# A two-layer transformer block kernel: the start-up transfers, the dummy products and the order of a few single steps

**Trace summary.** The page is one execution under the profiler, slowest core; times in us unless marked ns, Lnnn a source line. Parts: engine busy times, 40 slices in busy tenths (PEclk is TensorE's granted clock), DMA queues, the critical chain, the costliest instruction groups (busy, mean ns, idle before and its releaser), DMA issues.

```text
span 192.2 us, 5041 instructions; the slowest of 8 cores (190.8 to 192.2 us)
## 1 busy us (share of the span) xinstructions
PE 186.2 (97%) x1637; PEld 166.2 (86%) x1637; DVE 151.4 (79%) x536; ACT 132.3 (69%) x424; POOL 81.1 (42%) x122
## 2 busy tenths in 40 slices
PE   6999999999999989999999999999999999999994
PEld 6888897897968988999999988788799697999994
DVE  0369878879998795789999898897499889478681
ACT  3289999999987934024799867799986672853320
POOL 5104776688971862110028265737912780010000
PEclk9999999999999999999999999999999999999999
DMA  5903094370000000000000000000000000000010
GB/s 142 209 31 107 18 334 105 131 232 6 0 2 3 0 0 5 0 3 0 0 3 2 5 0 0 3 0 0 3 2 3 2 0 3 0 3 0 2 30 28
DMA packets 2617, 6.82 MB, mean 35 GB/s; under 512 B 416, under 2 KB 928, under 8 KB 2464
## 3 DMA queue, kind: packets, MB, share of 16 engines
q1 hardware_dynamic: 2160, 5.71, 10.2%
q10 hardware_dynamic: 432, 0.79, 1.6%
HBM read 6.23 MB, written 0.26 MB: 34 GB/s over the span
## 4 chain that ended last, share of the span: by engine, by line
PE 79%; issue 9%; DVE 5%; POOL 3%; ACT 1%; POOLq 0%; DVEq 0%
PE bank L682 13%; PE bank L721 12%; PE bank L694 11%; PE bank L708 10%; PE bank L613 9%; PE bank L615 8%; PE bank L614 8%; PE bank L610 4%; POOL probs L483 3%; PE bank L659 2%; PE bank L773 2%; DVE probs_t L888 1%; PE bank L635 1%; DVE xn L845 1%; ACT probs L555 1%
## 5 line engine op out<-in xcount | busy, mean ns | idle before, releaser
L483 POOL TENSOR_TENSOR probs<-probs,rec 128x512 f32<-128x512 f32 x32 | 32.5, 1040 | 31.2 <-DVE rec L881 31.1
L488 POOL TENSOR_TENSOR probs<-probs,rec 128x128 f32<-128x128 f32 x64 | 33.4, 551 | 26.0 <-DVE rec L881 25.9
L888 DVE COPY probs_t<-bank 128x384 f32<-128x384 f32 (+1 forms) x64 | 38.3, 615 | 5.4 <-PE bank L694 5.3
L555 ACT ACTIVATE probs<-bank,negmax 128x256 f32<-128x256 f32 x64 | 29.7, 485 | 5.9 <-DVE negmax L866 5.2
L694 PE MATMUL bank<-ident,probs 128*128 128x128 f32 x224 | 32.2, 276 | 0.5 <-DVE probs_t L888 0.5
L555 ACT ACTIVATE probs<-probs,negmax 128x128 f32<-128x128 f32 x64 | 28.4, 453 | 1.4 <-DVE negmax L874 1.4
L694 PEld LDWEIGHTS bank<-ident,probs 128*128 128x128 f32 x224 | 25.2, 141 | 4.5 <-issue 1.7
L708 PE MATMUL bank<-probs_t,values 128*64 128x256 f32 (+1 forms) x256 | 26.6, 357 | 0.1
L595 ACT ACTIVATE silu_s<-bank 128x256 f32<-128x256 f32 x31 | 11.4, 384 | 20.1 <-DVE raw_e L977 11.3
L708 PEld LDWEIGHTS bank<-probs_t,values 128*64 128x64 f32 x256 | 16.8, 137 | 8.2 <-issue 1.2
L866 DVE TENSOR_REDUCE negmax<-bank 128x2 f32<-128x512 f32 x32 | 20.8, 679 | 2.5 <-PE bank L682 2.5
(11 more groups left out here) (109 smaller groups left out, 446.7 us busy)
## 6 DMA issues: line engine op xcount, KB each, us to landing
raw_w<-in_attn_b SPq DMA_DIRECT2D x3, 512.0 KB, 5.3
raw_e<-in_experts SPq DMA_DIRECT2D x1, 1152.0 KB, 6.3
raw_w<-in_attn_a ACTq DMA_DIRECT2D x3, 256.0 KB, 6.6
raw_w<-in_attn_a SPq DMA_DIRECT2D x3, 256.0 KB, 8.0
raw_e<-in_experts SPq DMA_DIRECT2D x1, 576.0 KB, 5.5
raw_o<-in_attn_a SPq DMA_DIRECT2D x1, 512.0 KB, 4.2
raw_o<-in_attn_b SPq DMA_DIRECT2D x1, 512.0 KB, 6.3
x<-in_x SPq DMA_DIRECT2D x2, 128.0 KB, 6.3
```

The costliest lines, as they stand in the source:

```text
L483: last = eng.tensor_tensor(probs[:, h % PROBS, :, :], probs[:, h % PROBS, :, :], rec[:, h % PROBS, :].unsqueeze(2).to_broadcast([P, TILES, ...
L488: last = eng.tensor_tensor(part, part, rec[:, h % PROBS, t:t + 1].to_broadcast([P, (t + 1) * P]), ALU.mult)
L555: last = eng.activation(probs[:, h % PROBS, t, 0:keys], scored, ACT.Exp, scale=-1.0 if causal else 1.0, bias=negmax[:, h % PROBS, t:t + 1] ...
L888: eng.tensor_copy(probs_t[:, h % TURNS, 0:cols], bank_of("turn", h)[:, 0:cols]).then_inc(turn_taken, 1)
```

**Timings so far.**

| | before |
|---|---|
| time, median of 3 runs | 194.27 us |
| times of the 3 runs | 193.84, 194.27 and 196.77 us |
| span of the profiled execution, slowest core | 192.2 us |
| spans of the eight cores | 190.8 to 192.2 us |
| TensorE busy | 186.2 us (97%) |
| VectorE busy | 151.4 us (79%) |
| ScalarE busy | 132.3 us (69%) |
| GpSimd busy | 81.1 us (42%) |
| chain that ended last: share of TensorE | 79% |
| moved by DMA | 6.82 MB |

**Reference program.**

```python
x = x + attn_a(layernorm(x))      # 16 heads of 64, causal, softmax(q k / 8) v, w_o
x = x + ffn(layernorm(x))         # shared expert + top 2 of 16 experts
x = x + attn_b(layernorm(x))      # X + P: 16 heads, full softmax, exact gelu, Wpost
x = x + ffn(layernorm(x))
# layernorm: (x - mean) / sqrt(var + 1e-5)
```

**Change tried.** The first x and pieces 0 and 1 are asked for on SyncE's queue, and pieces 5, 4, 2, the second x and piece 3 on the same queue once piece 0 has landed; ScalarE asks for nothing. The dummies are bf16 products of a zeroed tile of 256 columns instead of fp32 transposes, 21 instead of 31 ahead of the first real step, and they wait for that tile instead of for the identity. Products come in the order 1, 0, dummies, 3, 2. The epsilon is added from a tile instead of as an immediate. The lists of ScalarE and VectorE follow the new order of the pieces, and single steps are moved: `take_turn:21` ahead of `max:28`, `rec:29` ahead of `hidden:2`, `hidden:23` behind `eps:7` (VectorE), and `b_low:2.0` from behind `const:3` to behind `scale:29` (GpSimd).

```diff
 "pe"
-        fill:31 x_t:0=0 qk:1=1 qk:3=2 fill:6 qk:0=3 qk:2=4 scores:0=5,6
+        fill:21 x_t:0=0 qk:1=1 qk:0=3 fill:6 qk:3=2 qk:2=4 scores:0=5,6
 "act"
-        x_full:0 a_hi:0 x_hi:0 a_hi:1 a_hi:4 qk_hi:1 a_hi:2 qk_hi:0 a_hi:5 qk_hi:2 a_hi:3 qk_hi:3 exp:0 exp:1 exp:3
+        x_full:0 a_hi:0 x_hi:0 qk_hi:1 qk_hi:0 a_hi:1 a_hi:5 a_hi:4 qk_hi:2 a_hi:2 qk_hi:3 exp:0 a_hi:3 exp:1 exp:3
 "dve"
-        stats:0 eps:0 norm:0 a_lo:4 a_lo:1 x_lo:0 a_lo:2 a_lo:5 max:0
+        stats:0 eps:0 norm:0 x_lo:0 a_lo:1 a_lo:5 a_lo:4 a_lo:2 max:0
-        router:0.1 max:28 take_turn:21 rec:31
+        router:0.1 take_turn:21 max:28 rec:31
-        router:0.7 hidden:2 hidden:5 take_turn:30 cw_split:0.0 cw_split:0.1 rec:29 cw_split:0.2
+        router:0.7 rec:29 hidden:2 hidden:5 take_turn:30 cw_split:0.0 cw_split:0.1 cw_split:0.2
-        weigh:19 hidden:23 add:5 stats:7 eps:7 hidden:22
+        weigh:19 add:5 stats:7 eps:7 hidden:23 hidden:22
 "pool"
-        const:3 b_low:2.0 pow:2 ... scale:26 scale:29 b_low:2.1
+        const:3 pow:2 ... scale:26 scale:29 b_low:2.0 b_low:2.1
...
+        idle = sb("idle", [P, SEQ], BF16)
+        eps_tile = sb("eps_tile", [P, TILES])
...
         @block.sync
             eng.dma_start(x_flat[:, 0:TILES * P], x_in[0]).then_inc(loaded_x[0], 16)
-            for j in (4, 5, 3):
+            for j in (0, 1):
+                load_piece(eng, j)
+            eng.wait_ge(loaded_a[0], 16)
+            for j in (5, 4, 2):
                 load_piece(eng, j)
             eng.dma_start(x_flat[:, TILES * P:2 * TILES * P], x_in[1]).then_inc(loaded_x[1], 16)
+            load_piece(eng, 3)
...
         @block.scalar
-            for j in (0, 1, 2):
-                load_piece(eng, j)
...
         @block.tensor
-            eng.wait_ge(consts, IDENT)
+            eng.wait_ge(idle_made, 1)
             def fill(count):
                 for _ in range(count):
-                    eng.transpose(banks[7][:, 0:P], ident[:, :], ident[:, :])
+                    eng.matmul(banks[7][:, 0:SEQ], idle[:, 0:P], idle[:, :], start=True, stop=True)
+                eng.wait_ge(consts, IDENT)
...
         @block.vector
+            eng.memset(idle[:, :], 0.0).then_inc(idle_made, 1)
+            eng.memset(eps_tile[:, :], EPS).then_inc(eps_known, 1)
...
             def plus_eps(stage):
+                eng.wait_ge(eps_known, 1)
-                eng.tensor_scalar(var[:, stage % 2, :], moments[:, stage % 2, :, 1], EPS, None, ALU.add)\
+                eng.tensor_tensor(var[:, stage % 2, :], moments[:, stage % 2, :, 1], eps_tile[:, :], ALU.add)\
```

More of the change, by code:

```diff
@@ L42 @@
     "pe": """
-        fill:31 x_t:0=0 qk:1=1 qk:3=2 fill:6 qk:0=3 qk:2=4 scores:0=5,6 scores:1=7,1 scores:2=3,0 scores:3=4,5 v:1=2
+        fill:21 x_t:0=0 qk:1=1 qk:0=3 fill:6 qk:3=2 qk:2=4 scores:0=5,6 scores:1=7,1 scores:2=3,0 scores:3=4,5 v:1=2
         v:2=6 qk:4=1 qk:5=4 v:3=5 qk:7=2 v:0=6 x_t:1=7 turn:0=0 qk:6=4 turn:3=3 turn:2=0 scores:5=7,1 scores:4=5,4
         turn:1=0 v:6=1 qk:9=6 turn:5=5 qk:8=4 qk:10=0 turn:4=3 turn:7=7 turn:6=2 av:0=1 scores:6=4,7 scores:7=2,3
-        scores:8=5,1 scores:9=7,6 turn:8=3 turn:11=2 qk:12=0 turn:10=3 av:2=4 av:1=6 av:3=7 turn:13=4 turn:9=5
@@ L47 @@
[L47 to L71, removed]
@@ L72 @@
-        gate_up:35=7 down:30 spread:35=0 gate_up:34=4 spread:32=6 spread:34=5 down:31 down:33 down:29 down:32 down:28
-        down:34 down:35""",
+        scores:8=5,1 scores:9=7,6 turn:8=3 turn:11=2 qk:12=0 turn:10=3 av:2=4 av:1=6 av:3=7 turn:13=4 turn:9=5 qk:11=2
+        out:0=6 out:3 out:1 turn:12=5 v:5=7 turn:15=3 out:2 turn:14=0 scores:11=4,1 scores:12=5,2 scores:10=0,7 av:5=4
+        av:6=3 av:7=1 av:4=7 turn:18=3 out:5 turn:16=4 turn:17=0 out:6 out:7 turn:19=7 out:4 turn:22=1 qk:15=5 qk:13=2
@@ new lines @@
+        v:7=6 turn:23=7 qk:14=5 v:4=3 x_t:2=1 turn:20=6 scores:15=2,0 scores:13=7,4 scores:14=1,5 turn:21=3 logits:0=0
+        gate_up:1=6 gate_up:2=2 av:9=5 av:11=7 av:10=4 av:8=0 turn:25=1 gate_up:4=3 gate_up:3=5 turn:24=6 gate_up:5=1
+        gate_up:0=7 gate_up:6=0 gate_up:7=4 turn:27=6 turn:30=7 out:10=5 out:8 turn:26=2 turn:28=1 out:11 out:9
+        turn:29=7 turn:31=2 cw_t:0=6 av:12=3 av:15=2 av:13=6 av:14=7 out:12 spread:5=4 spread:3=3 spread:4=1 out:13
+        out:15 out:14 spread:8=0 gate_up:8=6 spread:2=7 spread:6=2 spread:7=3 down:0=1 down:4 down:5 spread:1=4 down:3
@@ new lines @@
+        down:2 down:1 x_t:3=5 down:6 down:7 down:8 gate_up:9=7 logits:1=2 gate_up:11=4 gate_up:10=3 gate_up:14=6
+        gate_up:13=0 gate_up:15=5 x_t:4=1 gate_up:12=2 gate_up:17=7 cw_t:1=3 gate_up:16=4 spread:10=0 qk:17=1
+        spread:11=3 spread:15=5 spread:13=2 qk:16=0 spread:12=6 qk:18=5 v:8=3 scores:17=2,1 scores:16=7,0 scores:18=3,5
+        qk:20=4 spread:17=1 qk:19=6 down:10=0 down:11 spread:16=1 down:15 down:13 spread:14=7 down:17 scores:19=6,4
+        scores:20=2,7 turn:32=1 qk:21=5 down:14 down:9 down:16 down:12 turn:34=3 turn:35=6 turn:33=2 qk:23=1 v:11=0
@@ new lines @@
+        qk:22=4 turn:37=5 x_t:5=7 v:10=6 scores:21=0,3 scores:22=4,2 turn:36=6 v:9=5 qk:25=7 qk:26=3 turn:38=0 qk:24=5
+        v:15=1 turn:39=4 scores:23=0,6 scores:24=5,2 av:17=7 av:18=3 av:16=7 turn:43=4 turn:41=0 qk:27=7 turn:45=3
+        v:12=1 turn:40=0 turn:44=3 scores:26=6,7 scores:25=0,2 scores:27=4,5 av:20=1 av:19=3 turn:42=7 turn:47=6
+        qk:29=1 qk:28=2 turn:46=7 qk:30=0 v:14=6 v:13=5 turn:50=7 av:23=4 av:21=3 av:22=2 scores:28=1,0 scores:29=5,4
+        turn:54=3 turn:51=2 turn:48=6 out:21=7 qk:31=3 out:16 out:19 turn:49=6 turn:55=1 out:23 out:18 out:17 out:22
@@ new lines @@
+        turn:53=4 out:20 turn:52=6 scores:31=3,5 scores:30=2,0 av:25=1 av:26=4 av:24=7 av:27=6 x_t:6=2 turn:57=0
+        turn:59=4 turn:58=3 turn:60=6 logits:2=2 gate_up:19=5 gate_up:23=4 turn:61=0 gate_up:18=2 turn:63=6 turn:62=3
+        turn:56=0 gate_up:20=7 av:30=1 av:29=6 av:31=0 av:28=3 cw_t:2=5 gate_up:21=2 out:24=0 out:30 out:25 out:31
+        out:27 spread:21=1 spread:19=3 spread:20=5 spread:23=6 out:28 out:26 spread:22=7 out:29 gate_up:24=2
+        gate_up:22=5 gate_up:26=1 gate_up:25=3 down:21=4 spread:26=0 x_t:7=5 down:18 spread:25=2 spread:24=6 down:19
@@ L74 @@
+        logits:3=5 gate_up:27=6 gate_up:28=1 gate_up:30=7 down:20 gate_up:29=3 down:24 down:22 gate_up:32=5
+        gate_up:31=2 cw_t:3=0 down:25 gate_up:33=1 down:26 spread:29=6 spread:31=3 down:23 spread:30=7 spread:28=0
+        spread:33=2 down:27=1 gate_up:35=7 down:30 spread:35=0 gate_up:34=4 spread:32=6 spread:34=5 down:31 down:33
+        down:29 down:32 down:28 down:34 down:35""",
     "act": """
-        x_full:0 a_hi:0 x_hi:0 a_hi:1 a_hi:4 qk_hi:1 a_hi:2 qk_hi:0 a_hi:5 qk_hi:2 a_hi:3 qk_hi:3 exp:0 exp:1 exp:3
+        x_full:0 a_hi:0 x_hi:0 qk_hi:1 qk_hi:0 a_hi:1 a_hi:5 a_hi:4 qk_hi:2 a_hi:2 qk_hi:3 exp:0 a_hi:3 exp:1 exp:3
@@ L76 @@
         take_v:1 take_v:2 exp:7 exp:2 qk_hi:5 exp:5 x_hi:1 qk_hi:4 take_v:3 qk_hi:6 exp:6 take_v:0 exp:4 exp:11 exp:8
         qk_hi:7 take_v:6 qk_hi:8 exp:10 exp:9 heads:0 qk_hi:9 e_hi:1 e_hi:4 qk_hi:10 exp:13 exp:15 exp:14 heads:2
-        exp:12 heads:1 exp:18 heads:3 qk_hi:12 b_hi:2.0 exp:19 exp:17 qk_hi:11 b_hi:1.0 take_v:5 e_hi:2 exp:16
-        b_hi:1.1 e_hi:3 exp:22 heads:6 heads:5 heads:4 exp:23 heads:7 b_hi:0.1 e_hi:0 exp:25 exp:20 qk_hi:15 exp:21
-        take_v:7 qk_hi:13 b_hi:2.1 x_hi:2 qk_hi:14 take_v:4 b_hi:0.0 exp:24 exp:30 exp:31 exp:26 silu:1 exp:28 exp:27
@@ L81 @@
[L81 to L90, removed]
@@ L91 @@
-        silu:29 silu:32 take_cw:3 silu:31 silu:33 silu:35 silu:34""",
+        exp:12 heads:1 exp:18 heads:3 qk_hi:12 b_hi:2.0 exp:19 exp:17 qk_hi:11 b_hi:1.0 take_v:5 e_hi:2 exp:16 b_hi:1.1
+        e_hi:3 exp:22 heads:6 heads:5 heads:4 exp:23 heads:7 b_hi:0.1 e_hi:0 exp:25 exp:20 qk_hi:15 exp:21 take_v:7
+        qk_hi:13 b_hi:2.1 x_hi:2 qk_hi:14 take_v:4 b_hi:0.0 exp:24 exp:30 exp:31 exp:26 silu:1 exp:28 exp:27 heads:9
+        router_exp:0 exp:29 heads:11 heads:8 heads:10 silu:3 silu:0 silu:2 silu:5 silu:7 silu:4 take_cw:0 heads:12
@@ new lines @@
+        silu:6 heads:13 heads:14 heads:15 silu:8 x_hi:3 silu:9 router_exp:1 silu:10 silu:11 silu:13 silu:12 x_hi:4
+        silu:15 take_cw:1 silu:14 silu:16 qk_hi:17 silu:17 qk_hi:16 qk_hi:18 take_v:8 exp:35 exp:33 qk_hi:20 qk_hi:19
+        exp:32 exp:34 exp:37 exp:36 exp:38 exp:40 exp:39 qk_hi:21 exp:41 qk_hi:23 take_v:11 qk_hi:22 x_hi:5 take_v:10
+        exp:43 exp:42 take_v:9 exp:44 qk_hi:25 qk_hi:24 exp:45 qk_hi:26 heads:17 exp:46 heads:16 heads:18 take_v:15
+        qk_hi:27 exp:47 exp:49 exp:48 take_v:12 exp:53 exp:52 heads:20 exp:51 exp:50 exp:55 qk_hi:29 exp:54 qk_hi:28
@@ new lines @@
+        heads:19 qk_hi:30 gelu:2.1 take_v:13 heads:23 heads:21 heads:22 take_v:14 gelu:2.0 gelu:2.3 gelu:2.2 exp:56
+        qk_hi:31 exp:59 exp:58 exp:57 exp:60 exp:61 heads:26 exp:62 x_hi:6 heads:27 exp:63 router_exp:2 silu:19
+        gelu:3.1 heads:24 heads:25 silu:18 heads:31 gelu:3.0 heads:30 gelu:3.3 heads:28 take_cw:2 silu:21 silu:20
```

(50 more changed lines are left out.)

**Predicted.** The prediction took TensorE to bound the kernel from the first scores on, so gains at the start should nearly all reach the end. Its terms summed to -0.9 us, about 193.4 us, range 192.3 to 195.0 us.

**After the run.** Slower: a run takes 1.0% more time than it did.

The changed kernel took 196.84 us (median of 13 runs), the kernel before 195.03 us (13 runs, three of them those of the table above). Ratio of the executions that can be compared: 1.0105, 95% interval 1.0071 to 1.0138; the change made the kernel slower by about 1%, or 2 us. The ratios leave out executions in which a die was held at a lower clock and those that took over 1.5% more than the fastest of their kernel, so they don't follow from the two medians; in the last two experiments nearly every execution had a die at a lower clock, so those are read by their cores at full clock alone.

A forecast was written before the change was run, and what follows sets the result against it.

The forecast's parts named there:

- moves of single VectorE or GpSimd steps: Single steps moved in the lists of VectorE and GpSimd: should bring little, a gain of 0 to 0.2 us.
- TensorE is bound nearly all the time: From the first scores on, TensorE is busy nearly always (10.00 of 10 us in one stretch); start savings nearly all reach the end.
- x 0.3 to 0.5 us earlier: At the start, x first on its queue with no second queue beside it: lands 0.3 to 0.5 us earlier than 4.91 us.
- fewer dummies: At the start, 21 dummies instead of 31, starting near 0.9 us, should end before x is ready: 0.5 us gained.
- the order of products: At the start, products 1 and 0 need only the first piece, and pair 0's scores find copies sooner: 0.2 us gained.
- the pieces that are asked for later: Pieces 5, 4, 2 and 3, asked for near 5.5 us; v:1 at 15.84 us leaves room: average cost 0.2 us.
- the rival that the prediction gave 196 us: A 1.4 us pause before the transposed x puts part of 4.3 us TensorE work at up to half pace; no separate chance.

The follow-up runs named there:

- the last two experiments: SyncE asks for all pieces without waiting for piece 0, in the changed kernel with four single steps put back and in the whole changed kernel: 213.13 and 213.51 us.

**Why the prediction missed.**

Forecast were 193.4 us, a gain of 0.9 us; the kernel became slower by 1.05% (0.7 to 1.4%).

**The main cause: one GpSimd step was moved beside two small VectorE operations, TensorE then stood idle for 2 us, and its clock fell behind that.** `b_low:2.0`, a subtraction of 1.28 us on GpSimd, was moved behind `scale:29`, just ahead of `b_low:2.1`. The pair runs from 68.1 to 70.7 us, and the two `cw_parts` operations of VectorE took 1.15 and 1.19 us instead of 0.19. The turn behind them waited 1.98 us instead of 0.50. With that step alone put back, and all else as changed, the wait was 0.99 us and the ratio 1.0006 (0.9966 to 1.0045) instead of 1.0105.

The prediction said that moves of single VectorE or GpSimd steps bring little, and its sum had them at 0 to 0.2 us of gain. This is the step that failed: one of the four moves lost about 1%, 2 us. The prediction gave no reason for its term, and it looked neither at which operations of the other engine run beside the new place nor at the clock behind a wait. The trace of before had the first price: adding epsilon to two elements took 0.96 us beside the same subtraction, 0.17 elsewhere. The Trainium skill, page "GPSIMD Engine Reference", section "Key points", says that GpSimd shares its SBUF interfaces with VectorE and that there is contention with VectorE instructions that have two SBUF inputs or run in a 2-port mode. The trace agrees for the `cw_parts` operations, which have two such inputs, with 1146 and 1185 ns against 192; a VectorE product with one operand in PSUM took its usual 0.41 us at 71.20 us of the kernel before, beside a GpSimd subtraction that had begun at 71.14. That the operand spared it isn't shown: `prob_r`, with two inputs in SBUF, also kept its 0.18 us, 0.02 us behind the start of a subtraction.

**What the idle time costs beyond itself.** In the profiled execution after, cores 0 and 5 restart at 71.82 and 71.80 us. Core 0 keeps a granted clock of 1.00 and ends at 191.4 us; core 5 has 0.76, 0.50 and 0.89 in the three stretches of 2 us behind 72 us and ends at 193.0: a drop costs 1.6 us. Core 5 from 74 to 76 us (busy time of PE, PEld, DVE, ACT and POOL, then the granted clock):

```profile
74.00:76.00 2.00, 2.00 (x16) 1.42 (x14) 0.69 (x2) 0.52 (x2) 0.00 (x0) 0.50 0.00 0
```

Cores with a mean clock under 0.995 were 34 of 72 after; before they were none of 160, or 9 of 216 with the longer executions that the ratio leaves out. With dummy products in the idle time, and the turn not a bit earlier, they were 5 of 72 and the ratio 1.0052: filling the gap took away about half of the loss, with 95% intervals that overlap (1.0021 to 1.0083, against 1.0071 to 1.0138). What exactly TensorE must lack for the drop is open. Around the wait it did only transposes: on core 0 the output products end near 69.5 us and the next products begin at 72.65, while before the change that stretch ran from 70.8 to 72.3 us. The two levels are 1.00 and 0.50 (2.4 and 1.2 GHz), and 0.76 and 0.89 are means over a stretch with both. The Trainium skill, page "TensorE: Matmul & The Clock Gate", Part 1, likewise has the activity gate pass 4 or 8 of 8 pulses and nothing between; the 0.50 of the stretch from 74 to 76 us on core 5 agrees.

**The moved steps were no mere loss.** In the kernel before, with the four moves and nothing else, the ratio was 1.0035 (0.9998 to 1.0073). They took away a wait of 0.47 us near 54 us and one of 0.14 us, and added 1.5 us to one at 71 us, on a path where TensorE has no slack. The prediction was right that TensorE is bound nearly all the time, and that is why this counted.

**The start: near the forecast on the median core, a loss on the slowest.** Forecast were x 0.3 to 0.5 us earlier, 0.5 us from fewer dummies and 0.2 us from the order of products, less 0.2 us for the pieces that are asked for later. (With the moved steps the terms add up to -1.0 us at their middles, not -0.9; that changes nothing.) VectorE starts on x at 2.86 to 3.77 us over the eight cores instead of 3.60 to 4.91, in the median 1.1 us earlier (3.06 instead of 4.20), more than twice the term, and the median start of the first v product (the first work on the values) over the eight cores went from 15.15 to 14.44 us, 0.7 us. But the metric is the slowest core, and there it went from 15.84 to 16.69. Two things did it:

- ScalarE waited up to 2.04 us for piece 4 (core 4), before by at most 0.5 us, ahead of the copy that the scores need. The prediction gave the later pieces 0.2 us, as v:1 was far enough off; ScalarE's list puts them ahead of `qk_hi:2`, needed sooner. The late request isn't the whole cause: with the start-up part alone and all pieces asked for at once, ScalarE still waited 0.99 and 1.20 us for these pieces on two of four cores. Why the pieces land late is open.
- TensorE paused 0.59 us ahead of the transposed x on core 2, and its first eight products took 3.48 us instead of 1.99. This is the rival that the prediction gave 196 us, by a half pace behind a pause (of 1.4 us there); it came on one core, where x landed late. That 196 us lies near the measured 196.84 is luck, as the start-up part alone lost no more than 0.7% by its interval. The granted clock of this stretch, 6 to 10 us, says 1.00 all the same. The Trainium skill, page "TensorE: Matmul & The Clock Gate", Part 1, warns that clock events in traces have been seen to be unreliable. This trace agrees: a dummy took 421 ns at the start and 272 ns later under the same 1.00, and the durations decide.

The row of ScalarE's wait, core 4 of the changed kernel:

```profile
12.39 0.63 ACT L517 ACTIVATE w_hi<-raw_w 128x512 fp32r<-128x512 f32 x1 [2.04 <-DMA raw_w<-in_attn_a]
```

With all four steps back the start-up part gave 1.0029 (0.9987 to 1.007): no gain that can be measured.

**How both parts add up to more than each.** The slowest core is one that drew both. From core 0 (v:1 at 14.39 us, no drop, 191.4 us) core 2 differs by 2.3 us at v:1 and 1.6 us for a drop: 191.4 + 2.3 + 1.6 = 195.3 us, which is its span; core 4 in the same way 191.4 + 1.9 + 1.6 = 194.9 us, its span too. This sum is an explanation of one execution, not a run of its own.

**What to carry to other kernels.**

Before a step of GpSimd is moved, look which VectorE operations with operands in SBUF run beside its new place and what waits for them: a tiny one can last nearly as long as the GpSimd operation does (here 1.15 us instead of 0.19). Price an idle stretch of TensorE on a bound path at its length plus the chance of a clock drop (here 1.6 us, on about half of the cores behind 2 us), and let useful or dummy work cover it. In a metric of the slowest of eight cores, read an early transfer from the latest core, not the median one.

**What the runs showed that was not expected.**

- A 128x32 operation on VectorE took 1146 to 1152 ns, on every core of the changed kernel, beside a GpSimd subtraction of 1.26 to 1.34 us; a 128x2 one took 0.96 us, with an immediate before and, in the changed kernel with `b_low:2.0` put back, with the epsilon tile as well.
- 26 products of zeros in the gap of 2 us kept the clock at 1.00 behind it, on all eight cores of the profiled execution.
- The kernel before has rare long executions that the ratios don't show: 11 of 39 with no die at a lower clock took 196.77 to 199.33 us, and the seven of them whose cores are on record had a core at a mean clock of 0.991 or 0.983 and a span of 195.2 to 196.7 us. With the new start-up, the changed kernel with `b_low:2.0` put back, with all four moved steps put back or with dummies in the gap took 196.34 us at most in 27 such executions. So the new start-up may well remove a late start that the median doesn't see. The late x at 6.71 us in the kernel with the moved steps alone shows what one looks like; that these executions had the same isn't shown, as no trace of one was kept.
- The dummies ran at 421 ns, and later at 272 ns, under a granted clock of 1.00 in both stretches.
